# Causal mask of an attention stage: a multiplication on VectorE replaced by an added bias from TensorE

**Profiler page.** One profiled execution on the slowest core, in us unless ns is written; L12 is line 12 of the kernel. 1 busy time (PEld: TensorE's weight loads), 2 busy tenths in 40 slices (PEclk: granted clock), 3 DMA queues, 4 the chain that ended last, 5 costly groups with the idle time before them and its releaser, 6 DMA issues. The chain is left out here.

```text
span 4848.9 us, 49358 instructions; the slowest of 8 cores (4765.3 to 4848.9 us)
## 1 busy us (share of the span) xinstructions
PE 2783.4 (57%) x17064; PEld 1418.4 (29%) x17064; DVE 1805.7 (37%) x4471; ACT 1034.9 (21%) x1128; POOL 45.5 (1%) x68
## 2 busy tenths in 40 slices
PE   0166546677711216767676366546777536767675
PEld 0022113333311114434342122113333224444442
DVE  1121144332333355645455111143221445554643
ACT  0011013455411131101010011024446331101010
POOL 0000000000000000000000000000000000000000
PEclk9999756655555559888798799756665668989888
DMA  7500012211054303444444400000000013445444
GB/s 123 164 26 18 18 70 79 69 58 49 27 159 128 127 15 79 126 113 128 111 137 129 154 19 18 18 9 18 18 18 1 9 31 74 139 114 143 122 135 148
DMA packets 472113, 380.91 MB, mean 79 GB/s; under 512 B 340674, under 2 KB 373570, under 8 KB 466756
## 3 DMA queue, kind: packets, MB, share of 16 engines
q1 hardware_dynamic: 460612, 335.81, 24.5%
q0 software_dynamic: 11264, 41.95, 2.7%
HBM read 335.77 MB, written 41.94 MB: 78 GB/s over the span
## 5 line engine op out<-in xcount | busy, mean ns | idle before, releaser
L80 ACT ACTIVATE b_pt<-b_lp,b_cb 128x1024 bf16<-128x1024 f32 (+3 forms) x640 | 622.5, 985 | 626.8 <-PE b_lp L80 395.2
L80 PE MATMUL c_op<-c_w2b,c_hq 128*128 128x512 bf16 x2048 | 541.0, 412 | 300.5 <-DMA c_w2b<-w2t_s 224.0
L80 PE MATMUL b_av<-V,b_pt 128*128 128x65 bf16 x5120 | 382.9, 240 | 336.8 <-DVE b_pt L80 240.5
L80 PE MATMUL c_hp<-c_xq,c_w1b 128*128 128x257 bf16 x4096 | 533.9, 286 | 66.9 <-ACT c_H L80 58.3
L80 PEld LDWEIGHTS b_av<-V,b_pt 128*128 128x128 bf16 x5120 | 295.5, 125 | 633.5 <-issue 633.5
L80 PEld LDWEIGHTS c_hp<-c_xq,c_w1b 128*128 128x128 bf16 x4096 | 416.3, 103 | 215.0 <-issue 113.9
L80 ACT ACTIVATE c_H<-c_hp,c_cb 128x512 bf16<-128x512 f32 x256 | 175.9, 687 | 1322.6 <-DVE c_H L80 843.1
L80 PE MATMUL b_lp<-Q,K 64*128 64x512 bf16 x1280 | 374.2, 601 | 11.0 <-DVE x L80 9.3
L80 PEld LDWEIGHTS c_op<-c_w2b,c_hq 128*128 128x128 bf16 x2048 | 201.7, 103 | 609.8 <-issue 425.7
L80 DVE TENSOR_TENSOR c_H<-c_hp,c_g1b 128x514 bf16<-128x514 f32 x256 | 176.9, 691 | 536.8 <-PE c_hp L80 536.7
L80 DVE TENSOR_TENSOR b_pt<-b_pt,c_tri 128x128 bf16<-128x128 bf16 x512 | 92.6, 222 | 624.8 <-ACT b_pt L80 624.8
(11 more groups left out here) (121 smaller groups left out, 2279.6 us busy)
## 6 DMA issues: line engine op xcount, KB each, us to landing
c_w2b<-w2t_s SPq DMA_DIRECT2D x256, 512.0 KB, 5.5
c_w1b<-w1t_s SPq DMA_DIRECT2D x128, 512.0 KB, 4.3
pw_stg<-w SPq DMA_DIRECT2D x32, 1024.0 KB, 4.9
wq_stw<-w SPq DMA_DIRECT2D x16, 2048.0 KB, 9.5
a_xt<-x SPq DMA_DIRECT2D x32, 512.0 KB, 3.5
b_xr<-x SPq DMA_DIRECT2D x32, 512.0 KB, 3.5
out<-c_obf POOLq DMA_DIRECT2D x32, 512.0 KB, 3.0
wq_s<-p_wbf POOLq DMA_DIRECT2D x16, 512.0 KB, 7.7
```

Of the source, the lines that this page charges most:

```text
L80: h = getattr(eng, en["name"])(*en["args"], **en["kwargs"])
```

**Old kernel.**

- time, median of 2 runs: 4802.65 us (4797.55 to 4807.75)
- time of the profiled execution: 4850.46 us
- span of its slowest core (core 5); all cores: 4848.9 us; 4765.3 to 4848.9 us
- TensorE matmul busy: 2783.4 us, 57%
- VectorE busy: 1805.7 us, 37%
- ScalarE busy: 1034.9 us, 21%
- attention, first sequence: first V matmul at 664.7 us
- attention, second sequence: last V matmul starts at 3812.7 us
- granted TensorE clock, 3420 to 3600 us: 0.56 of full speed

**Computes.**

```python
N_HEADS, D_HEAD, D_MODEL = (16, 64, 1024)      # x: (16, 2048, 1024)
q = jnp.einsum('bpm,hmd->bphd', x, Q_w) + Q_b
k = jnp.einsum('bpm,hmd->bphd', x, K_w) + K_b
v = jnp.einsum('bpm,hmd->bphd', x, V_w) + V_b
logits = jnp.einsum('bqhd,bkhd->bhqk', q, k) / math.sqrt(D_HEAD)
causal = jnp.triu(jnp.ones((s, s), dtype=bool), k=1)
logits = jnp.where(causal, NEG_MASK, logits)
scores = jax.nn.softmax(logits, axis=-1)
attn = jnp.einsum('bhqk,bkhd->bqhd', scores, v)
return jnp.einsum('bqhd,hdm->bqm', attn, O_w) + O_b
...
x = x + attn(layernorm(x))
x = x + ffn(layernorm(x))
```

**Modification.** The mask tile is turned once, at the start, from "1 on and above the diagonal" into "-10000 strictly above it, else 0". On each diagonal step two more matmuls, with this tile as the stationary operand and the identity as the moving one, add it onto the diagonal 128 columns of each head's logits in PSUM. The two VectorE multiplications after exp, and the V matmuls' wait for them, are gone. The memset stays.

```diff
         ve.inc(r.vector.memset(nmagic_bc[:, :], -MAGIC))
+        ve.inc(r.vector.tensor_tensor(trimask[:, :], trimask[:, :],
+                                      ident_bf[:, :], ALU.subtract))
+        ve.inc(r.vector.drain())
+        ve.inc(r.vector.tensor_single_scalar(trimask[:, :], trimask[:, :],
+                                             -10000.0, ALU.mult))
         r.emit()
...
                             start=True, stop=True, tile_position=(64, 0)))
+                        if kc >= 4 * p:
+                            ob = (kc - 4 * p) * 128
+                            for hh in range(2):
+                                tn.inc(r.tensor.matmul(
+                                    Lp[:, hh * 512 + ob:hh * 512 + ob + 128],
+                                    trimask[:, :], ident_bf[:, :],
+                                    start=False, stop=True,
+                                    skip_group_check=True))
                         tn_log[lb] = tn.v
...
                         r.wait(r.scalar, tn, tn_log[lb])
-                        ve_mask = 0
                         if kc < 4 * p:
...
                                 AF.Exp, scale=0.125, bias=Cbias[:, hp:hp + 1]))
-                            r.wait(r.vector, sc, sc_exp[lb])
-                            for hh in range(2):
-                                ve_mask = ve.inc(r.vector.tensor_mul(
-                                    pb[:, hh * 512 + o:hh * 512 + o + 128],
-                                    pb[:, hh * 512 + o:hh * 512 + o + 128],
-                                    trimask[:, :]))
                         r.wait(r.tensor, sc, sc_exp[lb])
-                        if ve_mask:
-                            r.wait(r.tensor, ve, ve_mask)
                         if kc == 0:
```

**After the run.**

| | before | after |
|---|---|---|
| time, median | 4808.09 us, 10 runs (4791.58 to 4852.18) | 4724.84 us, 11 runs (4714.69 to 4749.13) |
| profiled execution, span of its slowest core | 4848.9 us | 4747.6 us |
| first attention stage, mean of 8 cores | 670.4 us | 632.9 us |
| second attention stage, mean of 8 cores | 652.7 us | 621.2 us |
| both | 1323.1 us | 1254.1 us |

The account below looks back on a forecast made before the run. A chain through three engines set the diagonal step's 2.00 us; then TensorE would limit it, about 1.65 us. 0.35 us x 256 = 90 us, less some 7, gives 4803 - 83 = 4720 us, between 4665 and 4785.

Parts of the forecast that it names:

- the chain exp, mask, memset, next exp: Diagonal attention steps: mask and hand-over leave, about 0.46 us per step; the next memset no longer queues behind exp.
- TensorE then becomes the limit: Diagonal steps after the change: V 0.60, logits 0.61, bias 0.23, together 1.45 us; about 1.65 us with hand-overs.
- 0.35 us per step: Diagonal attention steps: about 1.65 us instead of 2.00, counted 256 times, 90 us.
- the prediction's 83 us: Whole kernel: gain left from 90 us after some 7 us taken off, 4803 - 83 = 4720 us.
- had taken something off: Some 7 us: later first exp in short blocks, and memset still waiting where VectorE sums weights in the first sequence.
- the five pieces: Old diagonal step: exp 0.90, to VectorE 0.10, masking 0.36, next memset 0.48, back to ScalarE 0.10 us.
- The cost of the bias: Diagonal steps: two added 128-column matmuls on TensorE, estimated at 0.2 to 0.25 us for the pair.
- The way to the other side: Bias pair costs 0.9 us through non-overlapping weight loads; TensorE needs 2.11 us, kernel about 4830 us; slower by over 2%: 0.05.

**Why the prediction was right, and where its sum was not.**

The prediction said 4720 us, and the kernel took 4724.84. The main cause is the one it named: the multiplication by the mask left the chain exp, mask, memset, next exp, which ran through VectorE's queue. The two attention stages, 1323.1 us together, fell by 69.0 us, and three steps from the old kernel to the new show how. Adding the bias matmuls alone made them 20.9 us longer. Letting the V matmuls go without waiting for VectorE, while VectorE still did multiplications of the same size in the same place, took 34.6 us off. Taking those idle multiplications out of VectorE's queue took off another 55.3 us, an estimated 10.5 of them through a higher clock. Together 20.9 - 34.6 - 55.3 = -69.0 us.

So, in this order of steps, the larger share of the gain doesn't come from the V matmuls, which the profile before named as those that waited for the mask (240.5 us). It comes from the memset of the next step, which stood behind exp and mask in VectorE's program order and held up the next exp. The prediction had both.

**The step that failed: "TensorE then becomes the limit."** The prediction added up 0.60 us of V matmuls, 0.61 of logits and 0.23 of bias to 1.45, and from there came to 1.65 us per step. The steps take 1.77 to 1.82 us, though TensorE alone needs only 1.30 from one step's logits to the next where nothing holds it up. The limit is another chain, over two steps, in which TensorE's instructions are links but the memset is one too: exp 1.04, V matmuls 0.53, logits 0.54, bias with its hand-over to VectorE 0.69, memset with its hand-over 0.80, 3.60 us in all. The memset needs none of those logits, but it was written to wait for them. With the memset issued ahead of the logits, and the same instructions on TensorE, the stages fell by another 99.3 us and the kernel to 0.9652 of the one before: the wait left in the chain was worth more than the whole change, also without the share of the clock (an estimate of 67 us of the 99.3 at equal clock, against 57 for the change). In a block that stayed at the lower clock, two of three steps then went at TensorE's pace, so the prediction's limit was the next one behind the chain. In the second attention stage of the changed kernel no engine was full: TensorE was busy for 483.0 of 621.0 us with matmuls and for 239.5 with weight loads, ScalarE for 312.4, VectorE for 143.2. What paid was moving a memset on VectorE, with the same instructions on every engine. The Trainium skill (Perfetto Trace Analysis, "Identifying the Most-Contended Engine") advises to find the engine with the highest occupancy, judging TensorE by its weight loads and achieved arithmetic and not by its matmul busy time, and to optimize that engine first; here the occupancies alone did not point to the memset.

**The term that was mis-sized: 0.35 us per step.** From 2.00 us the step went to 1.78, 0.2 us less. And the prediction counted it 256 times, while a block (one pair of heads in one query block) has four diagonal exps and so only three steps between them. In the medians over all cores these three became 0.18, 0.22 and 0.23 us shorter; behind the last exp the V matmuls start 0.46 us earlier, and the first diagonal exp comes 0.29 us later. Such a block gained 23.61 - 22.80 = 0.81 us at equal clock in the longer query blocks, against the 1.3 us that the prediction's 83 us over 64 blocks amount to. The blocks of the first query block gained more: 8.45 to 7.41 us in the second sequence and 10.65 to 9.46 in the first, where VectorE also sums weights. The prediction had taken something off there. That makes 48 x 0.81 + 8 x 1.04 + 8 x 1.19 = 57 us. A smaller slip: the five pieces that the prediction lists for the old step add up to 1.94 us and not 2.00; the rest is a gap of 0.06 us before the memset.

**What it did not have: the clock.** Most of the remaining 12 us of the stages' 69 lies in the blocks in which TensorE's clock rises for a while: at a granted clock of 0.58 a block of the last query block takes 22.12 to 22.32 us, at 0.50 it takes 22.80. Over the eight cores, and without the first pair of heads of a query block, the clock rose in 144 of the 336 blocks of the three longer query blocks, which were 0.56 to 0.61 us shorter: 10.5 us per core. In the kernel before it rose in none of the 336. The other 14 us up to the full difference of 83 lie outside attention, within what the cores differ there. So it is partly luck that the time came out near 4720: a gain that was put too high met two that were not foreseen.

**The cost of the bias was sized well where it was looked for.** The prediction had 0.2 to 0.25 us of TensorE time for the pair of bias matmuls on a step. In the trace of the changed kernel, where all that follows was ready, the V matmuls started 0.72 us after the logits (3604.64 to 3605.36) against 0.57 without a bias (3602.11 to 3602.68), and the next logits 1.30 us after them (3605.94) against 1.10 (3603.21), so the pair takes 0.15 to 0.20 us of the engine. What it hadn't separated is the latency: the pair needs 0.39 us until its result is there. The first diagonal exp of a block starts 1.03 us after its logits (3604.64 to 3605.67), where one without bias starts 0.74 us after them (3602.11 to 3602.85). The prediction had 0.2 us for this, and the runs show 0.3.

**The way to the other side did not come about.** The prediction's strongest case for a slower kernel supposed 0.9 us for the pair, with no row for that figure, because a full-height weight load between half-height ones would not overlap. The trace shows the pair done in 0.39 us.

**What to carry to other kernels.**

When several engines pass a small tile around, list each instruction that stands in front of the next link in its engine's program order: the memset that stood behind the mask was worth more than the wait that the profile put beside the mask. After a link is taken out, follow the chain again from the trace before naming a new limit; here it was a wait that nothing in the data asked for, and removing it alone gave 99.3 us of stage time against the change's 69.0. An operation moved to TensorE should be priced twice: by the time for which it occupies the engine (0.15 to 0.20 us for this pair of bias matmuls), and by the time until its result can be used (0.39 us). What stays open: the kernel before with its memset moved ahead of the mask multiplication was not run, so whether the bias still pays once the memset is out of the way is not shown.

**What was not expected of the hardware.**

More work on TensorE in less time came with a higher clock. In seven blocks of the last query block (16 key chunks each, second sequence), the granted clock was 0.50 (the lower level, 1.2 GHz) throughout in the kernel before and in the changed kernel without the bias, and 0.58 in three of seven in the changed kernel, where TensorE spends 1.2 us more per block and waits less. More work alone did not do it: the kernel before with the bias added has the same 19.04 us of matmuls in a block of 23.97 us, and its seven blocks stayed at 0.50. Part of what the bias costs in the changed kernel at equal clock, an estimated 43 us, was so given back: its cost in the stages was 34.2 us. A higher clock did not help everywhere: with idle multiplications left in VectorE's queue, two of the seven blocks had 0.57 and took 23.43 and 23.44 us, as the others did, because there the exps wait for VectorE. With the memset moved ahead of the logits the clock was 0.58 to 0.67 in every one of those blocks.

The two levels also show in the durations of a bias matmul: 290 ns in the median and 219 at the least; on core 5, those at a granted clock of 0.50 last 286 to 315 ns, those at full clock 219 to 230. The Trainium skill (TensorE: Matmul & The Clock Gate, "Single matmul latency") gives (219 + N) / 1.2 ns at the lower and (398 + N) / 2.4 at the higher clock, estimates of 289 and 219 ns for 128 columns; the trace agrees.
